# A new table of operations for the projection of pooled embeddings

## The edit

`ALONE`, the number of chunks met by tile 0 alone, falls from 20 to 16, and the rest of the table is new. With it 41 loads are made instead of 46. Bias matmuls are used in operations 0 to 51 (before: 0 to 19) and the wide bias after that, so there are 25 wide bias loads instead of 53. A place in the ring is reloaded when all earlier loads' places are free as well (`free`), and the subtractions of the loads stand at other rows (`9 * free[v] // 4` for `2 * last[v - RING]`).

```diff
--- before.py
+++ after.py
@@ -32,18 +32,21 @@
 
 
 
-ALONE = 20
+ALONE = 16
 VISITS = (
     [(c, (0,)) for c in range(ALONE)]
     + [(c, (1,)) for c in range(ALONE - RING, ALONE)]
-    + [(c, (0, 1)) for c in range(ALONE, CHUNKS)]
-    + [(c, (2,)) for c in range(CHUNKS - RING, CHUNKS)]
-    + [(c, (1, 2)) for c in range(5)]
-    + [(c, (3,)) for c in (21, 22, 23, 24, 0, 1, 2, 3, 4)]
-    + [v for n in range(5) for v in ((5 + n, (1, 2, 3)), (ALONE - 4 + n, (3,)))]
-    + [(10, (1, 2, 3))]
-    + [(c, (2, 3)) for c in range(11, 16)]
+    + [(c, (0, 1)) for c in range(16, 20)]
+    + [(c, (0, 1, 2)) for c in range(20, CHUNKS)]
+    + [(c, (2,)) for c in range(16, 20)]
+    + [(c, (3,)) for c in range(16, 21)]
+    + [v for n in range(4) for v in ((21 + n, (3,)), (n, (1, 2, 3)))]
+    + [(c, (1, 2, 3)) for c in range(4, 7)]
+    + [(c, (2, 3)) for c in range(7, ALONE)]
 )
+
+
+SPREAD_FROM = VISITS.index((16, (3,)))
 
 
 
@@ -74,12 +77,15 @@
     assert users == TILES * P and chunk * CHUNKS == items and chunk <= 512 and chunk % 2 == 0
     loads, work = plan()
     last = [max(n for n, w in enumerate(work) if w[0] == v) for v in range(len(loads))]
+
+    free = [None] * RING + [max(last[:v + 1 - RING]) for v in range(RING, len(loads))]
     begin = [min(n for n, w in enumerate(work) if w[1] == q) for q in range(TILES)]
     turn = [None] + [b - TURN_LEAD for b in begin[1:]]
 
 
-    spreads = [e for e in range(len(VISITS)) if e >= ALONE]
-    seeds = {n: i for i, n in enumerate(n for n, w in enumerate(work) if w[2] >= ALONE)}
+    spreads = list(range(SPREAD_FROM, len(VISITS)))
+    seeds = {n: i for i, n in enumerate(n for n, w in enumerate(work) if w[2] >= SPREAD_FROM)}
+    first_spread = min(seeds) - BANKS - SPREADS - 2
     seeds_by = {s: max(i for n, i in seeds.items() if work[n][2] == e) + 1 for s, e in enumerate(spreads)}
     none = float(1 << 24)
 
@@ -208,7 +214,7 @@
         def _(sp):
             def load(v):
                 if v >= RING:
-                    sp.wait_ge(projected, last[v - RING] + 1)
+                    sp.wait_ge(projected, free[v] + 1)
                 sp.dma_start(w_raw[:, v % RING], w_view[:, :, columns(loads[v])]).then_inc(w_landed[v % RING], 16)
 
             def store(n):
@@ -228,7 +234,7 @@
                 load(v)
             for n in range(len(work)):
                 for v in range(RING, len(loads)):
-                    if last[v - RING] == n:
+                    if free[v] == n:
                         load(v)
                 store(n)
             for b in range(OUTS):
@@ -407,11 +413,11 @@
                 if n + BANKS in seeds:
                     seed(n + BANKS)
                 for s in range(len(spreads)):
-                    if s < SPREADS and n == ALONE - BANKS - SPREADS - 2 + s or s >= SPREADS and n + BANKS in seeds and (
+                    if s < SPREADS and n == first_spread + s or s >= SPREADS and n + BANKS in seeds and (
                             seeds[n + BANKS] + 1 == seeds_by[s - SPREADS]):
                         spread(s)
                 for v in range(RING, len(loads)):
-                    if last[v - RING] + HIGH_LAG == n:
+                    if free[v] + HIGH_LAG == n:
                         high(v)
 
 
@@ -633,7 +639,7 @@
 
             for m in range((TILES - 1) * LATER_ROWS):
                 for v in range(RING, len(loads)):
-                    if 2 * last[v - RING] + LOW_LAG == m:
+                    if 9 * free[v] // 4 + LOW_LAG == m:
                         low(v)
                 add_row(m)
                 q = 1 + m // LATER_ROWS
@@ -645,7 +651,7 @@
                     user_low(q - 1)
             user_low(TILES - 1)
             for v in range(RING, len(loads)):
-                if 2 * last[v - RING] + LOW_LAG >= (TILES - 1) * LATER_ROWS:
+                if 9 * free[v] // 4 + LOW_LAG >= (TILES - 1) * LATER_ROWS:
                     low(v)
 
 
```

## The computation

```python
valid = sequence_ids < emb_table.shape[0]
safe_ids = jnp.where(valid, sequence_ids, 0)
seq_emb = emb_table[safe_ids] * valid[..., None]
denom = jnp.maximum(valid.sum(axis=1, keepdims=True), 1.0)
user_repr = seq_emb.sum(axis=1) / denom        # 512 x 512
logits = user_repr @ proj_w + proj_b           # 512 x 12500
```

## Baseline

| what | value |
|---|---|
| median of 3 runs | 375.16 us (372.93 to 376.35) |
| profiled execution | 374.92 us, span 373.1 us |
| busy | TensorE 329.4 us (88%), VectorE 229.1, ScalarE 196.3, GpSimd 148.0 |
| DMA | 110.81 MB, mean 297 GB/s |
| TensorE waits for VectorE's mean | 9.4 us, 2 times, longest 7.8 |
| TensorE waits for w_lo | 8.0 us in 8 waits before a bias matmul, 8.4 us in 2 waits before the first weight matmul |
| granted clock by 40 us from 80 us on | 0.96, 0.87, 0.91, 0.91, then 1.00 |

### One profiled run, no edit

The page is one execution under the profiler, slowest core; times in us unless marked ns, Lnnn a source line. Parts: engine busy times, 40 slices in busy tenths (PEclk is TensorE's granted clock), DMA queues, the critical chain, the costliest instruction groups (busy, mean ns, idle before and its releaser), DMA issues.

```text
span 373.1 us, 4631 instructions
## 1 busy us (share of the span) xinstructions
PE 329.4 (88%) x1504; PEld 271.1 (73%) x1504; DVE 229.1 (61%) x403; ACT 196.3 (53%) x248; POOL 148.0 (40%) x144
## 2 busy tenths in 40 slices
PE   0898899997876499969989958999999999999996
PEld 0777888875654388848868847888888878888885
DVE  8988785549999894069975419950047775552000
ACT  1555611145757033278634158844478787886431
POOL 4777777783665467525677754000000000000000
PEclk9999899998999599979999996999999999999999
DMA  8999648999997759994899998566999989984222
GB/s 285 375 387 386 238 124 296 398 390 393 393 387 241 252 155 374 386 394 141 265 348 349 390 390 299 159 188 175 383 392 393 391 309 372 372 285 146 86 103 89
DMA packets 58149, 110.81 MB, mean 297 GB/s; under 512 B 8030, under 2 KB 51728, under 8 KB 58124
## 3 DMA queue, kind: packets, MB, share of 16 engines
q1 hardware_dynamic: 39292, 73.22, 53.2%
q0 software_dynamic: 11200, 23.71, 19.2%
q10 hardware_dynamic: 7632, 13.57, 11.3%
HBM read 97.88 MB, written 25.60 MB: 331 GB/s over the span
## 4 chain that ended last, share of the span: by engine, by line
PE 47%; DMA 22%; DVE 16%; SPq 6%; issue 4%; ACT 3%; DVEq 1%; ACTq 0%
DMA logits_dram<-late 17%; PE out_ps L336 16%; PE out_ps L343 15%; PE out_ps L338 15%; DVE w_lo L503 8%; SPq L212 6%; DVE acc L563 5%; DMA w_raw<-weight_dram 5%; ACT w_hi L366 2%; ACT late L379 1%; PE user_ps L318 1%; DVE keys L466 1%; DVE top L462 1%; DVEq L204 0%; DVE mean L569 0%
## 5 line engine op out<-in xcount | busy, mean ns | idle before, releaser
L247 POOL DMA_INDIRECT rows<-table_dram,pick x140 | 147.8, 1056 | 85.5 <-DVE acc L563 44.8
L503 DVE TENSOR_TENSOR w_lo<-w_raw,w_hi 128x500 fp32r<-128x500 f32 x184 | 124.6, 679 | 83.1 <-ACT w_hi L366 77.1
L336 PE MATMUL out_ps<-w_hi,user_hi 128*128 128x500 f32 x400 | 160.1, 400 | 9.0 <-DVE w_lo L503 8.4
L338 PE MATMUL out_ps<-w_lo,user_hi 128*128 128x500 f32 x400 | 158.8, 397 | 0.0
L379 ACT ACTIVATE late<-out_ps 128x500 f32<-128x500 f32 x100 | 58.4, 584 | 124.2 <-PE out_ps L343 74.3
L343 PE MATMUL out_ps<-w_hi,user_lo 128*128 128x500 f32 x400 | 108.4, 393 | 0.4 <-DVE user_lo L519 0.4
L336 PEld LDWEIGHTS out_ps<-w_hi,user_hi 128*128 128x128 f32 x400 | 77.8, 195 | 26.4 <-DVE w_lo L503 9.3
L366 ACT ACTIVATE w_hi<-w_raw 128x2000 fp32r<-128x2000 f32 x46 | 85.9, 1867 | 17.3 <-DMA w_raw<-weight_dram 12.7
L338 PEld LDWEIGHTS out_ps<-w_lo,user_hi 128*128 128x128 f32 x400 | 77.7, 194 | 15.7
L343 PEld LDWEIGHTS out_ps<-w_hi,user_lo 128*128 128x128 f32 x400 | 76.5, 192 | 16.5 <-DVE user_lo L519 0.8
L563 DVE SCALAR_TENSOR_TENSOR acc<-rows,weight,acc 128x512 f32<-128x512 f32 x99 | 69.9, 750 | 19.1 <-DMA rows<-table_dram,pick 18.9
(11 more groups left out here) (44 smaller groups left out, 43.7 us busy)
## 6 DMA issues: line engine op xcount, KB each, us to landing
w_raw<-weight_dram SPq DMA_DIRECT2D x46, 1000.0 KB, 13.1
logits_dram<-late SPq DMA_DIRECT2D x100, 250.0 KB, 6.2
late<-bias_dram ACTq DMA_DIRECT2D x53, 250.0 KB, 5.9
rows<-table_dram,pick POOLq DMA_INDIRECT x140, 6.2
late<-ids_dram SPq DMA_DIRECT2D x1, 300.0 KB, 3.4
late<-ids_dram SPq DMA_DIRECT2D x1, 100.0 KB, 2.0
late<-bias_dram SPq DMA_DIRECT2D x2, 48.8 KB
```

Source lines behind the costliest of these rows:

```text
L247: pool.indirect_dma_start(rows[:, n % ROW_RING, :], None, table_dram, bass.IndirectOffsetOnAxis(pick[:, q, k:k + 1].bitcast(U32), 0), boun ...
L336: pe.matmul(out_ps[b], user_hi[:, q, k, :], w_hi[:, j, k, :], start=False, stop=False, skip_group_check=n in seeds)
L338: pe.matmul(out_ps[b], user_hi[:, q, k, :], w_lo[:, j, k, :], start=False, stop=False, skip_group_check=n in seeds)
L503: ins = dve.tensor_tensor(w_lo[:, j, k, :], w_raw[:, j, k, :], w_hi[:, j, k, :].bitcast(F32), ALU.subtract)
```

## Expected

TensorE sets the end, operations following every 2.71 us; the table can win only its earlier waiting. 7.2 + 2 + 8 + 2 - 14 makes +5, less about 4: near 376 us, range 368 to 384.

## Measured

Run time went up by 4.9%.

The new table takes 393.12 us (median, 392.3 to 394.53) against 375.12 us: a ratio of 1.0491, with a 95% interval of 1.0433 to 1.0548. The forecast was 376 us, no change; the measured time is 18 us longer than before, 17 us above the forecast and outside its range.

A forecast was written before the change was run, and what follows sets the result against it.

The forecast's parts named there:

- The second mean, behind nine chunks instead of five: VectorE and DMA queues: nine w_lo chunks ahead of the mean, loads sharing queues with tile 2's rows; 2 us allowed.
- the strongest way to slower: Second mean on VectorE, behind nine chunks, comes 8 us late: 383 us; slower overall given 0.35.
- The rounding of the first reloaded chunk: ScalarE: load 25's rounding behind operation 57's copy, needed by operation 58; TensorE idles 6 us, plus 2 at low clock.
- 32 more bias matmuls: TensorE: 32 more operations begin with a bias matmul, 32 times 0.226, adding 7.2 us.
- 14 us of old waits: TensorE, operations 18 to 48: 8.4 us w_lo waits, 1.6 second mean, about 4 for two low-clock restarts, to win.
- The first two terms: TensorE: 7.2 us added by 32 bias matmuls and 14 us of old waits to win.
- 4 us more go with the bias traffic: DMA: about 4 us less, since the old burst of loads met bias traffic that is gone.
- The first turn, now before operation 14: TensorE: tile 1 turns before operation 14 for 18; operation 18 starts at about 129 for 127.5, 2 us later.

## Looking back

### Why the prediction was wrong

The main cause of the slowdown is the second users' mean. The new table turns it on TensorE four operations earlier, before operation 33, and puts nine subtracted weight chunks instead of five ahead of it on VectorE. TensorE waits 11.78 us for it, where it had waited 1.59, and restarts at the low clock. With four of the nine chunks moved behind the mean, and nothing else, the kernel took 378.2 us instead of 393.1.

- **The second mean, behind nine chunks instead of five, was allowed 2 us.** This is the step that failed. The forecast had the right path and gave it a size without working it out: 2 us, where the runs show 15.0. The first mean came 12.3 us earlier than before (113.68 for 126.00). Four more chunks are 16 times 0.678, or 10.9 us of VectorE, and the rest of its way from the first mean to the second became only some 3 us shorter: VectorE stood still for 14.81 us at the first of the nine chunks, whose rounding stands behind the copy of operation 21; in the kernel before it had stood 12.60 us at the first chunk, 0.91 at the next and 3.67 for gathered rows. So the second mean was 4.6 us early (184.11 for 188.71), but TensorE came for it 14.8 us earlier than before: four operations are some 11 us, and 4 us had been gained ahead of them. The forecast named this as the strongest way to slower, at 8 us late; in the trace operation 33 alone loses 14.8 us.
- **The rounding of the first reloaded chunk stands behind the copy of operation 57, while operation 58 needs it: 6 us and 2 for the restart.** Right in place and size. The wait was 6.49 us, the loss in the trace 8.4, and with that one rounding two operations earlier the kernel took 384.9 us, 8.3 less.
- **32 more bias matmuls cost 7.2 us on the busy engine; 14 us of old waits can be won; 4 us more go with the bias traffic.** The price of a bias matmul is right: over operations 20 to 28 the new table loses 2.0 us to the old, nine times 0.22. The first two terms together make -6.8, and the old table with only the bias changed measured -7.5 us (368.2 for 375.7). That they lie so close is in part luck: the 14 us were put down to the new table, but the bias change alone, with all 46 loads, takes the old waits of 3.31 and 5.13 us down to 0 and 1.40. As far as these runs show, the further 4 us counted the same relief a second time.
- **The first turn, now before operation 14, costs 2 us by operation 18.** Operation 18 came 0.6 us earlier than before, though TensorE waits 12.38 us ahead of the turn instead of 7.77. No loss there.
- **A wait that the forecast put at nothing.** The rule that a place is reloaded only when all earlier ones are free lets loads 33 to 36 go at one operation. Their four roundings then block ScalarE for 7.16 us, behind a copy that had itself waited 6.12 us for a store. The trace shows 4.3 us lost at operations 79 and 80. With the loads spread and both other edits made neither wait is left there and the kernel took 368.7 us; the loads were not spread alone.

The account in times: 375.1 - 7.5 (bias) + 15.0 (second mean) + 8.3 (operation 58) + 4.3 (four roundings, from the trace) = 395.2 us, for 393.1 measured. It closes to 2 us; closer is not to be expected, since the runs of the kernel before alone lie between 372.9 and 377.1 us. With its three waits taken out (four chunks behind the mean, one rounding earlier, the late loads spread), the new table takes 368.7 us, 24.4 less, and the old table with the bias change alone 368.2: five loads fewer (98.5 against 104.4 MB) bring nothing that these runs can show. That the loss is order and not work is seen there too: the new table has the same instructions with and without the three edits.

### What to carry to other kernels

A new order of operations moves every instruction whose place is counted from it; for each buffer that is freed, follow the copy, the rounding and the subtraction on their engines to the first matmul that needs them, and count the operations between. On an engine that takes its program in order, an instruction that waits holds back ready work behind it: put work that is needed late (four chunks here) behind the result that is needed early. When a change has several parts, price each alone: here one part gave 7.5 us and the rest lost 25.

### What the runs showed of the hardware

- With the new bias put into the old table, 25 wide bias loads fewer made 6.4 MB less traffic (104.40 MB for 110.81). Other queues' transfers landed some 2 us sooner in the stretch from 118 to 165 us (medians: a store after 8.7 us for 10.8, a load after 12.1 for 14.5), and the kernel became 7.5 us faster although 32 more matmuls (7.2 us) took their place. ScalarE's 32 seed copies went with them, and no run separates the two.
- After waits of 11.78 and 6.49 us TensorE's matmuls start 0.42 us apart instead of 0.226, the lower of its two clock levels, 1.2 for 2.4 GHz. After the wait of 2.50 us they started at full pace and fell to the low one after six matmuls:

```profile
329.46 0.46 PE L342 MATMUL out_ps<-w_hi,user_hi 128*128 128x500 f32 x1 [2.50 <-ACT out_ps L398]
329.77 0.39 PE L344 MATMUL out_ps<-w_lo,user_hi 128*128 128x500 f32 x1
...
331.05 0.62 PE L342 MATMUL out_ps<-w_hi,user_hi 128*128 128x500 f32 x1
331.47 0.62 PE L344 MATMUL out_ps<-w_lo,user_hi 128*128 128x500 f32 x1
```

  With the slow matmuls behind it that wait of 2.50 us cost 4.3 us. It does not always go so. At the same operation of the run in which only the first reloaded chunk's rounding was moved, TensorE waited 2.58 us, the granted clock stayed at the high level, and the cost was 2.8 us:

```profile
323.69 0.46 PE L342 MATMUL out_ps<-w_hi,user_hi 128*128 128x500 f32 x1 [2.58 <-ACT out_ps L398]
...
325.36 0.39 PE L344 MATMUL out_ps<-w_lo,user_hi 128*128 128x500 f32 x1
```

  The Trainium skill (TensorE: Matmul & The Clock Gate, section "Why this matters for your kernels") says that too long an idle gap between bursts of matmuls brings the half clock back; the trace agrees for the waits of 11.78 and 6.49 us, and for the short one the runs show both outcomes.
